# Routing stage of a DeltaNet and mixture-of-experts kernel: each row tile scaled at once, turned one projection later and scored another tile later

**Profile.** How to read it: one execution, slowest core, us unless ns; L and a number is a source line. 1 busy time by engine, 2 the same in 40 slices (tenths; PEclk the granted TensorE clock), 3 DMA queues, 4 the chain that set the end, 5 groups by cost and what they waited for, 6 DMA issues and landing times. The chain is left out here.

```text
span 4438.1 us, 131600 instructions
## 1 busy us (share of the span) xinstructions
PE 3992.3 (90%) x47876; PEld 3643.0 (82%) x47876; DVE 3484.2 (79%) x9803; ACT 3346.6 (75%) x9029; POOL 2391.0 (54%) x2511
## 2 busy tenths in 40 slices
PE   1999999999999999999999999999999665899991
PEld 0899889899988888989889899998998454788881
DVE  6899999999998888999999999999998222444446
ACT  2888888888888888888888888888888211555551
POOL 3667666766765666676666666676667023000005
PEclk6999999999999999999999999999999887899996
DMA  6223223323333333332333333233332232666664
GB/s 255 59 83 104 77 77 90 100 73 83 104 83 72 83 85 83 86 90 85 82 90 87 85 89 86 85 92 85 83 86 80 87 117 89 221 228 232 232 235 129
DMA packets 307823, 485.07 MB, mean 109 GB/s; under 512 B 38784, under 2 KB 252800, under 8 KB 288384
## 3 DMA queue, kind: packets, MB, share of 16 engines
q1 hardware_dynamic: 290448, 449.65, 34.4%
q0 software_dynamic: 6144, 16.79, 1.2%
q10 hardware_dynamic: 10608, 10.23, 0.7%
HBM read 352.02 MB, written 107.75 MB: 104 GB/s over the span
## 5 line engine op out<-in xcount | busy, mean ns | idle before, releaser
L1109 DVE SCALAR_TENSOR_TENSOR conv_acc<-bank,conv_sb,conv_acc 128x256 f32<-128x256 f32 x2304 | 1090.0, 478 | 14.1 <-ACT conv_acc L920 4.7
L669 PE MATMUL bank<-x_cur,w_cur 128*128 128x259 f16 (+1 forms) x6144 | 856.1, 275 | 27.9 <-DVE v_rows L1097 24.9
L1168 DVE CAST_PREDICATED xs_lev<-mask_sb,bank 128x256 f16<-128x256 uint16 x1536 | 663.1, 432 | 96.8 <-PE bank L733 74.1
L980 ACT ACTIVATE inv<-bank 128x256 f16<-128x256 f32 x1536 | 606.5, 395 | 73.8 <-PE bank L745 53.0
L669 PEld LDWEIGHTS bank<-x_cur,w_cur 128*128 128x128 f16 (+1 forms) x6144 | 565.0, 98 | 92.9 <-DVE v_rows L1097 25.8
L1291 POOL TENSOR_TENSOR decay<-decay_tok,cst 128x512 f32<-128x512 f32 x256 | 320.1, 1272 | 489.2 <-ACT decay_tok L954 489.2
L989 ACT ACTIVATE invt<-bank 128x256 f16<-128x256 f32 x1280 | 509.0, 398 | 90.4 <-PE bank L757 71.6
L788 PE MATMUL bank<-state,kq_t 128*128 128x128 f32 x2048 | 447.9, 301 | 2.0 <-DVE state L1191 2.0
L733 PE MATMUL bank<-inv,n_high 128*128 128x64 f16 x6144 | 431.7, 192 | 3.8 <-issue 1.2
L796 PE MATMUL bank<-rhs,inv_t 128*128 128x128 f32 x2048 | 427.8, 301 | 3.1 <-DVE rhs L1184 3.1
L803 PE MATMUL bank<-w_sol,k_rows 128*128 128x128 f32 x2048 | 422.4, 298 | 2.1 <-ACT w_sol L999 1.9
(11 more groups left out here) (245 smaller groups left out, 11501.8 us busy)
## 6 DMA issues: line engine op xcount, KB each, us to landing
w_cur<-w_parts_scratch SPq DMA_DIRECT2D x128, 1024.0 KB, 10.5
ew<-e_parts_scratch SPq DMA_DIRECT2D x117, 896.0 KB, 6.2
x_cur<-x_parts_scratch SPq DMA_DIRECT2D x128, 259.0 KB, 7.2
x_slots<-no_rows SPq DMA_DIRECT2D x128, 256.0 KB, 10.4
e_parts_scratch<-e_pair SPq DMA_DIRECT2D x96, 224.0 KB, 7.4
o_rows<-w_sol SPq DMA_DIRECT2D x512, 32.0 KB, 4.0
y_scratch<-y_buf SPq DMA_DIRECT2D x128, 128.0 KB, 10.1
y_in<-y_scratch SPq DMA_DIRECT2D x32, 512.0 KB, 4.0
```

The lines of the kernel that those rows point to most:

```text
L669: last = mm(bank[i % 2][:, 0:PW], w_cur[k.i % 2][:, wp, kt, c * P:(c + 1) * P].bitcast(BF16 if wp else F16), x_cur[k.i % 2][:, xp, kt, 0:P ...
L980: a(half(inv[k.i % R_LEV][g][:], l, 0), packed(halves(LEVT), l), ACT.Copy).then_inc(t_kept.sem, 1)
L1109: v.scalar_tensor_tensor(acc, bank[at % 2][:, i:i + TB], conv_sb[:, k.h, c, i:i + 1], acc, ALU.mult, ALU.add).then_inc(tap_step.sem if i < ...
L1168: v.copy_predicated(half(xs_lev[g][l - 1][:], l, 0), half(mask4(l), l, 0).bitcast(U16), packed(halves(LEVX), l)).then_inc(x_kept.sem, 1)
```

**Starting point.**

- time, median of 3 runs: 4454.95 us (4439.0 to 4459.3)
- span of the profiled execution: 4438.1 us
- PE busy: 3992.3 us (90%)
- DVE busy: 3484.2 us (79%)
- ACT busy: 3346.6 us (75%)
- POOL busy: 2391.0 us (54%)
- HBM: read 352.02 MB, written 107.75 MB

**Task.**

```python
x = L0_attn_x
x = _layernorm(x + attn(x), axis=-1)     # the attention ends with: o.reshape(b, t, h * dv) @ Wo
x = _layernorm(x + ffn(x), axis=-1)
...
    # within ffn, xf is x as (4096, 256)
    scores = jax.nn.softmax(xf @ gate_w.T + gate_b, axis=-1)
    top_w, top_idx = lax.top_k(scores, K)
    if NORM_TOPK:
        top_w = top_w / (top_w.sum(-1, keepdims=True) + 1e-20)
    comb = jnp.zeros((N, E), xf.dtype).at[jnp.arange(N)[:, None], top_idx].add(top_w)

    def step(acc, p):
        uw, ub, gw, gb, dw, db, w = p
        h = jax.nn.silu((xf @ gw.T + gb) * (xf @ uw.T + ub))
        return (acc + w[:, None] * (h @ dw.T + db), None)
```

**Modification.** A tile is scaled on VectorE right behind its own statistics. TensorE's order becomes project(i + 1), turn_row(i), score(i - 1). Projections rotate over three PSUM banks instead of two, loads over four buffers instead of two. The tiles are grouped 8, 8, 8, 4, 4 instead of 8, 8, 8, 8; `pick` is split in `shares` (behind tile first + n + 1) and `pick` (one tile later), and `place` follows one tile after that. The counts' totals move from bank 7 to the rear of bank 6, as bank 7 now holds scores.

```diff
--- before.py
+++ after.py
...
+GROUPS = ((0, 8), (8, 8), (16, 8), (24, 4), (28, 4))
+ROW_BUFS = 4
...
-    NG = NTT // GRP
+    NG = len(GROUPS)
+    PROJ, SCORE = (bank[0], bank[1], bank[4]), (bank[5], bank[7])
     wo = sb("wo", [P, H, D], F32)
     x2 = sb("x2", [P, NTT, D], F32)
-    y_in = [sb(f"y_in{i}", [P, H, P], F32) for i in range(2)]
-    x_in_b = [sb(f"x_in{i}", [P, D], F32) for i in range(2)]
+    y_in = [sb(f"y_in{i}", [P, H, P], F32) for i in range(ROW_BUFS)]
+    x_in_b = [sb(f"x_in{i}", [P, D], F32) for i in range(ROW_BUFS)]
...
             for i in range(NTT):
-                b, tb, half = i // (NTT // B), (i % (NTT // B)) // 2, i % 2
-                if i >= 2:
-                    sp.wait_ge(outp, i - 1)
-                    sp.wait_ge(added, i - 1)
-                sp.dma_start(y_in[i % 2][:], yv[b, tb, :, :, half * P:(half + 1) * P]).then_inc(y_ld[i % 2], 16)
-                sp.dma_start(x_in_b[i % 2][:], x_rows[i * P:(i + 1) * P, :]).then_inc(y_ld[i % 2], 16)
+                b, tb, half, r = i // (NTT // B), (i % (NTT // B)) // 2, i % 2, i % ROW_BUFS
+                if i >= ROW_BUFS:
+                    sp.wait_ge(outp, i - ROW_BUFS + 1)
+                    sp.wait_ge(added, i - ROW_BUFS + 1)
+                sp.dma_start(y_in[r][:], yv[b, tb, :, :, half * P:(half + 1) * P]).then_inc(y_ld[r], 16)
+                sp.dma_start(x_in_b[r][:], x_rows[i * P:(i + 1) * P, :]).then_inc(y_ld[r], 16)
...
-            def probabilities(g):
-                act.wait_ge(rt, RSTEPS * g + 3)
-                nc.scalar.activation(prob[:], tmp[:], ACT.Exp).then_inc(exped, 1)
-
-            deviation(0)
-            for i in range(NTT):
-                if i + 1 < NTT:
-                    deviation(i + 1)
+            def keep_turned(i):
                 act.wait_ge(x2_turn, i + 1)
                 if i >= 2:
                     act.wait_ge(logit, i - 1)
                 nc.scalar.activation(x2t[i % 2][:].rearrange("p a b -> p (a b)"), bank[2 + i % 2][:, 0:D], ACT.Copy).then_inc(x2t_kept, 1)
+
+            def keep_logits(i):
                 act.wait_ge(logit, i + 1)
-                nc.scalar.activation(logits[:, i], bank[4 + i % 2][:, 0:E], ACT.Copy).then_inc(logit_kept, 1)
-                if i % GRP == 1 and i > GRP:
-                    probabilities(i // GRP - 1)
+                nc.scalar.activation(logits[:, i], SCORE[i % 2][:, 0:E], ACT.Copy).then_inc(logit_kept, 1)
+
+            def probabilities(g):
+                n = GROUPS[g][1]
+                act.wait_ge(rt, RSTEPS * g + 3)
+                nc.scalar.activation(prob[:, 0:n], tmp[:, 0:n], ACT.Exp).then_inc(exped, 1)
+
+            for i in range(NTT):
+                deviation(i)
+                keep_turned(i)
+                if i:
+                    keep_logits(i - 1)
+                for g, (first, n) in enumerate(GROUPS):
+                    if i == first + n + 1:
+                        probabilities(g)
+            keep_logits(NTT - 1)
             probabilities(NG - 1)
...
             def project(i):
-                pe.wait_ge(y_ld[i % 2], 32 * (i // 2 + 1))
+                pe.wait_ge(y_ld[i % ROW_BUFS], 32 * (i // ROW_BUFS + 1))
                 if i == 0:
                     pe.wait_ge(b_small, 80)
-                if i >= 2:
-                    pe.wait_ge(added, i - 1)
+                if i >= 3:
+                    pe.wait_ge(added, i - 2)
                 for h in range(H):
-                    last = mm(bank[i % 2][:, 0:D], y_in[i % 2][:, h], wo[:, h], start=(h == 0), stop=(h == H - 1))
+                    last = mm(PROJ[i % 3][:, 0:D], y_in[i % ROW_BUFS][:, h], wo[:, h], start=(h == 0), stop=(h == H - 1))
                 last.then_inc(outp, 1)
 
-            def route(i):
+            def turn_row(i):
                 pe.wait_ge(x2_made, i + 1)
                 if i >= 2:
                     pe.wait_ge(x2t_kept, i - 1)
                 for k in range(KT):
                     last = nc.tensor.transpose(bank[2 + i % 2][:, k * P:(k + 1) * P], x2[:, i, k * P:(k + 1) * P], idf[:])
                 last.then_inc(x2_turn, 1)
+
+            def score(i):
                 pe.wait_ge(x2t_kept, i + 1)
                 if i >= 2:
                     pe.wait_ge(logit_kept, i - 1)
                 for k in range(KT):
-                    last = mm(bank[4 + i % 2][:, 0:E], x2t[i % 2][:, k], gw[:, k], start=(k == 0), stop=(k == KT - 1))
+                    last = mm(SCORE[i % 2][:, 0:E], x2t[i % 2][:, k], gw[:, k], start=(k == 0), stop=(k == KT - 1))
                 last.then_inc(logit, 1)
 
             def count(g):
+                n = GROUPS[g][1]
...
-                for t in range(GRP):
-                    last = mm(bank[7][:, 0:E], onesb2[:], either[:, t], start=(t == 0), stop=(t == GRP - 1))
+                flat = either[:, 0:n].rearrange("p a b -> p (a b)")
+                mm(bank[6][:, 0:n * E], beforeb[:], flat, start=True, stop=False)
+                for t in range(n - 1):
+                    m = n - 1 - t
+                    mm(bank[6][:, (t + 1) * E:n * E], onesb2[:], either[:, t, None, :].broadcast_to([P, m, E]),
+                       start=False, stop=(t == n - 2))
+                for t in range(n):
+                    last = mm(bank[6][:, GRP * E:(GRP + 1) * E], onesb2[:], either[:, t], start=(t == 0), stop=(t == n - 1))
                 last.then_inc(ranked, 1)
 
             project(0)
             for i in range(NTT):
                 if i + 1 < NTT:
                     project(i + 1)
-                route(i)
-                if i % GRP == 2 and i > GRP:
-                    count(i // GRP - 1)
+                turn_row(i)
+                if i:
+                    score(i - 1)
+                for g, (first, n) in enumerate(GROUPS):
+                    if i == first + n + 2:
+                        count(g)
+            score(NTT - 1)
             count(NG - 1)
...
+            def step(g, ins, value):
+                ins.then_inc(rt, 1)
+                dve.wait_ge(rt, RSTEPS * g + value)
+
+            def shares(g):
+                first, n = GROUPS[g]
+                lg = logits[:, first:first + n]
+                dve.wait_ge(logit_kept, first + n)
+                step(g, v.tensor_tensor(lg, lg, gb[:, None, :].broadcast_to([P, n, E]), ALU.add), 1)
+                step(g, v.tensor_reduce(zmax[:, 0:n], lg, AX.X, ALU.max), 2)
+                step(g, v.tensor_tensor(tmp[:, 0:n], lg, zmax[:, 0:n, None].broadcast_to([P, n, E]), ALU.subtract), 3)
+                dve.wait_ge(exped, g + 1)
+                step(g, v.tensor_reduce(zsum[:, 0:n], prob[:, 0:n], AX.X, ALU.add), 4)
+                step(g, v.reciprocal(zsum[:, 0:n], zsum[:, 0:n]), 5)
+                step(g, v.tensor_tensor(prob[:, 0:n], prob[:, 0:n], zsum[:, 0:n, None].broadcast_to([P, n, E]), ALU.mult), 6)
+                for i in range(n):
+                    v.max(top[:, i], prob[:, i]).then_inc(r_top, 1)
...
             for i in range(NTT):
                 dve.wait_ge(outp, i + 1)
-                dve.wait_ge(y_ld[i % 2], 32 * (i // 2 + 1))
-                v.tensor_tensor(xr[i % 2][:], bank[i % 2][:, 0:D], x_in_b[i % 2][:], ALU.add).then_inc(added, 1)
+                dve.wait_ge(y_ld[i % ROW_BUFS], 32 * (i // ROW_BUFS + 1))
+                v.tensor_tensor(xr[i % 2][:], PROJ[i % 3][:, 0:D], x_in_b[i % ROW_BUFS][:], ALU.add).then_inc(added, 1)
                 dve.wait_ge(added, i + 1)
                 v.bn_stats(stats[:], xr[i % 2][:]).then_inc(st_made, 1)
                 dve.wait_ge(st_made, i + 1)
                 v.bn_aggr(mv[:, i], stats[:]).then_inc(ag_made, 1)
-                if i:
-                    scale_rows(i - 1)
-                if i % GRP == 2 and i > GRP:
-                    pick(i // GRP - 1)
-                if i % GRP == 4 and i > GRP:
-                    place(i // GRP - 1)
-            scale_rows(NTT - 1)
+                scale_rows(i)
+                for g, (first, n) in enumerate(GROUPS):
+                    if i == first + n + 1:
+                        shares(g)
+                    elif i == first + n + 2:
+                        pick(g)
+                    elif i == first + n + 3:
+                        place(g)
+            shares(NG - 1)
             pick(NG - 1)
             place(NG - 1)
```

More of the change, by code:

```diff
@@ L1441, in experts @@
     b_small = sem("b_small")
-    y_ld = [sem("y_ld0"), sem("y_ld1")]
+    y_ld = [sem(f"y_ld{i}") for i in range(ROW_BUFS)]
     (outp, added, st_made, ag_made, rs_made, x2_made, x2_turn, x2t_kept, logit, logit_kept) = map(sem, (
@@ L1474, in _ @@
                 pool.wait_ge(slotted, g + 1)
-                for i in range(g * GRP, (g + 1) * GRP):
+                for i in range(GROUPS[g][0], sum(GROUPS[g])):
                     for c in range(2):
@@ L1571, in scale_rows @@
                     .then_inc(x2_made, 1)
-            def pick(g):
[L1575 to L1590, removed]
+            def step(g, ins, value):
+                ins.then_inc(rt, 1)
```

(33 more changed lines are left out.)

**After the run.** The edit saved 2.4% of the run time.

The changed kernel takes 4337.18 us (median of 4 runs, 4332.87 to 4341.66), the kernel before 4446.98 us (median of 4, 4436.53 to 4459.3): 110 us less, a ratio of 0.976 with a 95% interval of 0.9735 to 0.9784. The forecast was 4365 us, so the time lies in its range (4335 to 4396), 2 us above the lower edge.

The account below looks back on a forecast made before the run. The prediction took TensorE's own order, with its waits in each tile, to bound the projection stretch: 163 instead of 244 us, 81 less, plus 9 at the end, 90 less in all, gives 4365 us, 8 times in 10 between 4335 and 4396.

Parts of the forecast that it names:

- What bounded the stage: Between recurrence and experts: TensorE's own order bounds the projections, idling 1.69 us for the scaled row and 0.47 for the copy.
- The scaling chain of about 2.2 us: VectorE's and ScalarE's scaling of a tile, estimated at about 2.2 us, then fits behind a projection of 3.70 us.
- The tile before: In the projection stretch before the change, a tile takes 0.44 + 0.61 + 3.70 + 2.16, about 6.8 us.
- A tile costs TensorE's work alone: In the projection stretch after the change, a tile costs what TensorE does, 4.75 us: 152 us for 32.
- The softmax groups, the cold start and slow projections: Added to the projection stretch: 3 x 2.5 us for softmax waits, 2 us cold start, 2 us lower-clock projections.
- The clock stays at its upper level: In the projection stretch, only some projections run at the lower clock, 2 us; a 97% busy stretch was granted 1.00.
- the rival of a stretch at the lower level throughout: Projection stretch at the lower clock throughout: 6.6 us plus 1.0 + 0.5 a tile, kernel 4472 us; slower given 0.02.
- Four buffers keep up: Loads of the projection stretch: 640 KB per 4.75 us ask 138 GB/s, DMA share about 0.46, so four buffers suffice.
- The end of the stage: Behind the last projection: final group of 4, the one ahead scattered while routed; 8 scatters less, 10 us, counted as 9.
- The sum: Whole kernel: 81 us less in the projection stretch and 9 at its end, 90 us less, nearly all on the path.

**Why the prediction was right, and where its terms missed.**

What bounded the stage: right, and shown. Ahead of the change TensorE waited in each tile 1.69 us for VectorE's scaled row and 0.47 us for ScalarE's copy of the turned row, 59.4 and 15.1 us in all; after it, 6.6 and 0 us. That these two waits left every tile is the main cause of the 110 us. With the scaling alone put back one tile late (and each group's exponential a tile sooner), the kernel took 4396.76 us instead of 4337.18, and a tile 6.04 us instead of 4.12. With the scores alone put back behind the turn, it took 4354.46 us, and a tile 4.86. Their 1.92 and 0.74 us make the 2.65 us by which a tile was longer before. The first two projections follow each other directly in both kernels, so 30 tiles count, and they make 80 of the 92 us by which the projection stretch, from the first projection to the end of the last, became shorter. The rest is the clock, below.

The scaling chain of about 2.2 us fits behind a projection of 3.70: right. From the start of the sum to the end of the scaled row it took 2.07 us in the steady part (3535.47 to 3537.54), and no wait is left there on TensorE.

The tile before, put at 0.44 + 0.61 + 3.70 + 2.16, "about 6.8 us": these terms add up to 6.91, and the distance from one projection to the next was 6.77. The scores and the next projection overlapped by 0.15 us there too.

A tile costs TensorE's work alone, forecast at 4.75 us: the mechanism was right, the size was not. It took 4.12 us. The forecast added the durations 0.44 + 0.61 + 3.70 of operations that stood alone behind waits; without waits they took 0.38 + 0.51 + 3.70, and each began 0.15 to 0.16 us before the recorded end of the one ahead. That term was 20 us too large over 32 tiles (152 against 132), the largest miss of the sum.

The softmax groups, the cold start and slow projections, forecast at 7.5 + 2 + 2 = 11.5 us: too small, they took 21 us. The start of the stretch cost 2.3 us. The three groups inside it cost 6.5, 5.5 and 6.8 us, since not one but two waits came (1.75 us for the scaled row, about 1.4 for the picked experts), and since the projection behind them took 6.18, 5.28 and 6.47 us instead of 3.70. With the counting alone moved one tile later the second wait was gone and the projection stretch took 144.6 instead of 152.4 us; the tail, from there to the experts, grew by 4.0 us, and the kernel took 4329.29 us. The misses of 20 and 10 us stand against each other, and the stretch came out at 152 us where 163 were forecast. That is luck: with the groups as cheap as forecast, the kernel would by this sum have taken about 4328 us, an estimate, and left the stated range at its lower edge.

The clock stays at its upper level for most of the stretch: right. The mean granted clock rose from 0.89 to 0.92, where 1.00 is the level of 2.4 GHz and 0.50 that of 1.2, and the rival of a stretch at the lower level throughout did not come. In the kernel before, nine projections behind the groups took 4.93 to 6.65 us, 20.8 us over 3.70 each in sum, and in the changed kernel three, with 6.8 us. These 14 us, less 1.5 us by which the first two projections were slower after the change, are the part of the 92 that the tile does not explain; what the groups cost besides slow projections stayed the same, 11.7 us before and 11.9 after. The clock went with the waits: with the scaling alone put back late, twelve projections were slow instead of three. That the lower clock came behind waits is in keeping with the Trainium skill, "TensorE: Matmul & The Clock Gate", Part 1, by which the lower clock is the state of rest and activity of the array lifts it.

Four buffers keep up: right, and they are needed only a little. With two buffers in the changed kernel it took 4341.28 us, 4.1 more, which its runs hardly resolve, with 16 waits of about 0.4 us and a stretch 8.1 us longer; with four in the kernel before, the ratio was 1.0007 (0.9992 to 1.0023). The DMA share of the stretch rose from 0.36 to 0.57 and the traffic to 170 GB/s, more than the 0.46 and 138 GB/s that were forecast. The forecast read the 108 GB/s of the stretch before as loads, but they are all traffic: 32 tiles of 640 KB in 244 us are 86 GB/s, and the scatters come on top. At 4.12 us a tile the loads alone ask for 159 GB/s.

The end of the stage, forecast at 9 us less by half a group of scatters (8 x 1.26 = 10 us): this step failed in its mechanism. It became 6.0 us less (39.6 to 33.6 us from the last projection to the experts), and no scatter was saved there. The group ahead of the last was not scattered while it was routed: VectorE came to the last tile 3.3 us late, behind the picks of that group, and all 16 scatters of the last two groups still came behind the last projection. What was saved is their start, 6.4 us behind the last projection instead of 12.4. With groups of 8 throughout, the start was 11.6 us behind and the tail took 38.8 us, yet the kernel took 4337.25 us, so the 5 us of the tail were not to be seen in the whole time.

The sum: 90 us forecast, 110 measured by the medians, 98 between the two profiled executions. Of the difference between 90 and 98, the stretch accounts for +11 and the tail for -3; the stages that the change does not touch come to 0.3. The 12 us between 98 and 110 lie in which executions were profiled: the one of the kernel before (4438.1) was among its fastest and the one after was the slowest of its four. The forecast of 4365 was also counted from 4454.95 us, the median of three runs; with one more run the median of the kernel before is 4446.98, which is 8 of the 28 us between forecast and time. Why the kernel before varies by 29 us from run to run (4432.7 to 4461.5) while the changed one varies by 9 was not traced run by run. One hint: with four load buffers in the kernel before, whose tile is the same, the stretch took 251 us instead of 244, with eleven slow projections that cost 26.8 us instead of nine that cost 20.8.

The wait at the groups goes back to ScalarE's exponential: VectorE stood 3.81 us for it, of which 2.2 us passed until ScalarE had made the copies that stand ahead in its order, 1.28 us with a load of the activation table and 0.26 us with the exponential. With the exponential one tile sooner, in the run with the scaling late, VectorE stood 0.90 us. That order was not tried with the scaling at once. The Trainium skill, "ScalarE: Activation LUTs", section "What ACT_TABLE_LOAD costs", gives about 1283 ns for the load, as the trace shows, and a drain of about 1380 ns with each switch. Here the load began 0.01 us behind the end of the copy ahead of it, at 3540.35, and the exponential at 3541.64, 0.01 us behind the load's end, so the trace shows no such time on either side of the load.

**What to carry to other kernels.**

When an in-order engine waits in each tile for a result that another engine makes from its own last output, put one tile's worth of its independent work between the two, and check in the trace that no wait is left between two starts; the gain of several such waits can be read per tile, and they add. Take the price of the new tile from distances between starts without idle time, not from durations of operations that stood alone. Then look at the steps that come once in several tiles: once the steady part has no slack, each wait of 1.5 to 2 us there costs itself and often a slow operation behind it.

**What the runs showed of the hardware.**

A wait of TensorE of 1.7 us was enough for a fall of the clock, in some places and not in others. With 1.7 us of wait in every tile of 6.04 us, twelve single projections took 5.25 to 5.39 us instead of 3.70, while the kernel before, with 1.69 and 0.47 us of wait in 6.77 us, kept 3.70 us in ten tiles in a row. Behind a wait of 4.00 us it then had one slow projection (4.93 us), and behind the next two waits of 4.00 us four each, the first of them here:

```profile
3634.04 0.44 PE L1527 MATMUL bank<-idf,x 128*128 128x128 f32 x2 [4.00 <-DVE x L1570]
...
3636.32 6.32 PE L1519 MATMUL bank<-wo,y_in 128*128 128x256 f32 x16
```

With the counting alone one tile later in the changed kernel, the same wait of 1.75 or 1.76 us behind three groups brought 5.39, 5.39 and 3.70 us, at a granted clock of 0.68, 0.68 and 1.00. The granted clock of a stretch is thus not to be had from the share of idle time alone: it was 0.89 both in the kernel before, with 72 us of idle time in 244, and with the scaling put back late, with 51 us in 212; and it was 0.86 and 0.89 in two executions with the same tile of 6.77 us.
